# Graph attention layer on one core: the step of the rows with many neighbors moved to the last position, its stores and square roots rearranged

**Trace summary.** One profiled execution on the slowest core, in us unless ns is written; L12 is line 12 of the kernel. 1 busy time (PEld: TensorE's weight loads), 2 busy tenths in 40 slices (PEclk: granted clock), 3 DMA queues, 4 the chain that ended last, 5 costly groups with the idle time before them and its releaser, 6 DMA issues.

```text
span 297.2 us, 4767 instructions
## 1 busy us (share of the span) xinstructions
PE 253.8 (85%) x1548; PEld 217.4 (73%) x1548; DVE 222.8 (75%) x286; ACT 158.5 (53%) x452; POOL 162.8 (55%) x192
## 2 busy tenths in 40 slices
PE   2999999959598998998989999987899296999830
PEld 1444478949497997887989999885899295999820
DVE  0798908659999999999999999898885499841110
ACT  1055345530779877868865666534765155066510
POOL 6400047777575776866767887787777720011121
PEclk9999999757599999999999999997999989799985
DMA  7999964999998953353454354736440500000000
GB/s 239 345 400 405 396 204 163 350 343 377 375 316 281 328 177 91 120 158 94 137 160 123 116 149 131 264 89 183 127 131 15 152 23 0 20 18 20 1 6 31
DMA packets 31097, 52.45 MB, mean 176 GB/s; under 512 B 6905, under 2 KB 12669, under 8 KB 30955
## 3 DMA queue, kind: packets, MB, share of 16 engines
q1 hardware_dynamic: 17816, 27.41, 27.6%
q0 software_dynamic: 10528, 19.98, 22.3%
q10 hardware_dynamic: 2726, 4.73, 4.2%
HBM read 60.70 MB, written 6.42 MB: 226 GB/s over the span
## 4 chain that ended last, share of the span: by engine, by line
PE 33%; DVE 26%; issue 20%; POOL 15%; DMA 3%; ACT 1%; POOLq 1%; DVEq 0%; ACTq 0%
PE psum L571 10%; POOL gath L449 9%; DVE sc L1113 6%; DVE prod L1102 6%; DVE idx L1031 5%; PE psum L586 5%; POOL adj_ring L449 4%; PE psum L636 4%; PE psum L618 4%; PE psum L649 3%; PE psum L559 3%; DVE pv L1158 3%; DMA xt<-in_x_t_dram 2%; PE psum L595 1%; PE psum L626 1%
## 5 line engine op out<-in xcount | busy, mean ns | idle before, releaser
L449 POOL DMA_INDIRECT gath<-kv_table,idx x112 | 117.8, 1052 | 66.8 <-issue 55.0
L636 PE MATMUL psum<-h_t,w 128*128 128x128 f32 x544 | 67.4, 276 | 0.9 <-ACT h_t L914 0.9
L636 PEld LDWEIGHTS psum<-h_t,w 128*128 128x128 f32 x544 | 65.0, 192 | 2.5 <-ACT h_t L914 1.1
L649 PE MATMUL psum<-w,hid 128*128 128x256 f32 x272 | 63.7, 388 | 2.5 <-ACT hid L861 2.4
L649 PEld LDWEIGHTS psum<-w,hid 128*128 128x128 f32 x272 | 51.4, 194 | 9.9 <-ACT hid L861 3.2
L618 PE MATMUL psum<-eye,pv 128*128 128x128 f32 x288 | 40.5, 303 | 11.1 <-DVE pv L1158 11.1
L618 PEld LDWEIGHTS psum<-eye,pv 128*128 128x128 f32 x288 | 37.5, 159 | 13.2 <-issue 9.2
L817 ACT ACTIVATE squares<-adj_ring,minus_half 128x2048 f16<-128x2048 int32 x16 | 31.9, 1996 | 21.9 <-DVE gath L1024 18.1
L861 ACT ACTIVATE hid<-psum,b_fold 128x128 f32<-128x128 f32 x136 | 38.8, 369 | 7.6 <-PE psum L636 7.1
L1113 DVE TENSOR_REDUCE sc<-prod 128x64 f32<-128x2048 f32 x17 | 38.9, 2286 | 0.6
L1158 DVE TENSOR_TENSOR pv<-gath,psum 128x2048 f32<-128x2048 f32 x16 | 36.6, 2287 | 1.5
(11 more groups left out here) (138 smaller groups left out, 291.6 us busy)
## 6 DMA issues: line engine op xcount, KB each, us to landing
adj_ring<-in_adj_dram SPq DMA_DIRECT2D x64, 256.0 KB, 9.7
kv_table<-gath ACTq DMA_DIRECT2D x16, 256.0 KB, 5.5
gath<-kv_table SPq DMA_DIRECT2D x13, 256.0 KB, 3.3
w<-in_w_dram SPq DMA_DIRECT2D x2, 1024.0 KB, 7.2
out_dram<-outs SPq DMA_DIRECT2D x15, 128.0 KB, 2.6
gath<-kv_table,idx POOLq DMA_INDIRECT x112, 3.9
xt<-in_x_t_dram SPq DMA_DIRECT2D x3, 512.0 KB, 9.3
wkvq<-in_w_kvq_dram SPq DMA_DIRECT2D x1, 512.0 KB, 4.5
```

Of the source, the lines that this page charges most:

```text
L449: pool.indirect_dma_start(dst, None, table, bass.IndirectOffsetOnAxis(ap=ids, axis=0), bounds_check=N - 1, oob_is_err=False).then_inc(done ...
L636: last = mm(bank[FF1_BANK + f // HALF_FB][:, bass.ts(f % HALF_FB, P)], w1[:, k, bass.ts(f, P)], h1_t[:, k], start=f % HALF_FB == 0 and k = ...
L649: last = mm(dst, hid[:, f], w2[:, f], start=False, stop=f == FB - 1, skip_group_check=True)
```

**Timings so far.**

| what | value |
|---|---|
| median of 3 runs | 301.06 us (298.34 to 302.53) |
| profiled execution: time, span | 298.94 us, 297.2 us |
| TensorE matmul busy | 253.8 us (85%) |
| VectorE busy | 222.8 us (75%) |
| ScalarE busy | 158.5 us (53%) |
| GpSimd busy | 162.8 us (55%) |
| 112 gathers on GpSimd | 117.8 us busy, 1052 ns each |
| mean granted TensorE clock | 0.927 |

**Task.**

```python
mask = adj + eye(n)
q, k, v = (h @ Wq.T + bq), (h @ Wk.T + bk), (h @ Wv.T + bv)        # split into 8 heads
scores = where(mask == 0, -1e9, einsum('nhd,mhd->hnm', q, k) / sqrt(32))
ctx = einsum('hnm,mhd->nhd', softmax(scores), v).reshape(n, 256)
h1 = layer_norm(h + ctx @ Wo.T + bo, ln1_g, ln1_b)
ff = relu(h1 @ W1.T + b1) @ W2.T + b2                              # 256 -> 1024 -> 256
out = layer_norm(h1 + ff, ln2_g, ln2_b)                            # eps 1e-5 in both
```

**Modification.**

- The long rows go to position 16, the last one; the last tile is at position 15.
- All sixteen tiles are stored by plain DMAs; only the long rows are scattered, once, after all plain stores have landed. Before, the tile behind the long rows was scattered too, with the indices of its long rows put out of bounds, after the scatter of the long rows had landed.
- GpSimd computes the roots in steps 1 to 8 only. From step 9 on, ScalarE computes a guess, exp(-0.5 ln(var + eps)), and VectorE refines it by one Newton step of three small operations. VectorE's wait for the guess stands in the middle of its step, ahead of the softmax sums (at the long position between the two halves of the products).
- TensorE, at the last position, runs the feed-forward layers of position 15 whole before it sums the slots of the long rows; ScalarE has an order of its own for the last steps.
- ScalarE's copy of the row means of x moves from ahead of step 0 into it.

```diff
@@ -41,7 +41,8 @@
 OUT_RING = 3
 EARLY = 6
 FIRST = 4
-LONG = 15
+LONG = 16
+POOL_ROOTS = 8
 ITEMS = T + 1
 BEHIND = {0: (6,), 1: (7, 8), 2: (9, 10), 3: (11,), 4: (12,), 5: (13,), 6: (14,), 7: (15,)}
 SCANNED_BY = 8
@@ -122,6 +123,10 @@
         var_eps = sb("var_eps", [P, 2, 2])
         rstd = sb("rstd", [P, 2, 2])
         minus_mean = sb("minus_mean", [P, 2, 2])
+        eps = sb("eps", [P, 1])
+        log_var = sb("log_var", [P, 2, 2])
+        guess = sb("guess", [P, 2, 2])
+        newton = sb("newton", [P, 2, 2, 2])
         x_mean = sb("x_mean", [P, T])
         sum2 = sb("sum2", [P, 1])
         sumsq = sb("sumsq", [P, 2, 2])
...
@@ -398,7 +405,7 @@
             def fast():
                 for r in range(OUT_RING):
                     sp.wait_ge(stored[r], 16 * stores_of(r, LONG))
-                sp.wait_ge(long_stored, 16 * (ITEMS - LONG))
+                sp.wait_ge(long_stored, 16)
 
             def dense():
                 fast()
@@ -428,11 +435,12 @@
             g.memset(table_end[:], float(N)).then_inc(pool_consts, 1)
             g.memset(run[:].rearrange("p a n -> p (a n)"), 0.0).then_inc(pool_consts, 1)
             g.memset(long_x[:], 0.0).then_inc(pool_consts, 1)
+            g.memset(eps[:], EPS).then_inc(pool_consts, 1)
             g.iota(codes[:, :, SLOTS], [[-P, T]], base=N, channel_multiplier=-1,
                    allow_small_or_imprecise_dtypes=True).then_inc(pool_consts, 1)
             g.iota(own_no[:], [[P, T]], base=0, channel_multiplier=1,
                    allow_small_or_imprecise_dtypes=True).then_inc(pool_consts, 1)
-            pool.wait_ge(pool_consts, 11)
+            pool.wait_ge(pool_consts, 12)
             g.affine_select(out=eye[:], in_=eye[:], compare_op=ALU.not_equal, fill=1.0,
                             base=0, pattern=[[-1, P]], channel_multiplier=1).then_inc(pool_consts, 1)
             g.affine_select(out=not_eye[:], in_=ones[:], compare_op=ALU.not_equal, fill=0.0,
@@ -492,16 +500,11 @@
                     rows_of(long_gath[1][:, s], kv_table, rest_ids[:, s:s + 1], long_gathered[1])
                 rows_of(long_gath[1][:, SELF], kv_table, long_ids[:, SLOTS:SLOTS + 1], long_gathered[1])
 
-            def scatter(p):
-                wait_alone(pool, out_ready, p + 1)
-                if p == LONG:
-                    for r in range(OUT_RING):
-                        wait_alone(pool, stored[r], 16 * stores_of(r, LONG))
-                    ids, rows = long_ids[:, SLOTS:SLOTS + 1], long_out[:]
-                else:
-                    wait_alone(pool, long_stored, 16 * (p - LONG))
-                    ids, rows = plain_ids[:, p - LONG - 1:p - LONG], outs[:, p % OUT_RING]
-                pool.indirect_dma_start(out, bass.IndirectOffsetOnAxis(ap=ids, axis=0), rows, None,
+            def scatter():
+                wait_alone(pool, out_ready, LONG + 1)
+                for r in range(OUT_RING):
+                    wait_alone(pool, stored[r], 16 * stores_of(r, LONG))
+                pool.indirect_dma_start(out, bass.IndirectOffsetOnAxis(ap=long_ids[:, SLOTS:SLOTS + 1], axis=0), long_out[:], None,
                                         bounds_check=N - 1, oob_is_err=False).then_inc(long_stored, 16)
 
             pool.wait_ge(gath_zeroed, 2)
@@ -510,17 +513,14 @@
             for t in range(GATH_RING):
                 open_gather(t)
                 gather(t, range(NBRS))
-            for j in range(1, ITEMS + 3):
-                t = j + 2 if j < LONG - 2 else j + 1
-                if t < T and j != LONG - 2:
+            for j in range(1, LONG):
+                t = j + GATH_RING - 1
+                if t < T:
                     open_gather(t)
                     gather(t, range(FIRST))
-                    roots(j)
+                    if j <= POOL_ROOTS:
+                        roots(j)
                     gather(t, range(FIRST, NBRS))
-                else:
-                    roots(j)
-                if j > LONG + 3:
-                    scatter(j - 4)
                 if j == LONG - 5:
                     long_own()
                 elif j == LONG - 4:
@@ -529,8 +529,7 @@
                     long_first(range(4, 8))
                 elif j == LONG - 2:
                     long_rest()
-
-            scatter(ITEMS - 1)
+            scatter()
 
             def dense():
                 with pool.Fori(0, T) as t:
...
@@ -695,6 +694,15 @@
             for p in range(ITEMS + 1):
                 if p < ITEMS:
                     residual_1(p)
+                if p == LONG:
+                    for a in range(4):
+                        first_layer(p - 1, a)
+                    second_layer(p - 1)
+                    sum_slots(p)
+                    project(p)
+                    turn_norm(p)
+                    continue
+                if p < ITEMS:
                     sum_slots(p)
                 if p >= 1:
                     if p == 1:
@@ -837,8 +845,6 @@
                         last = af(xt[:, half_of_x, k], xt[:, half_of_x, k], ACT.Identity, bias=bo_cols[:, k:k + 1])
                     last.then_inc(x_biased, 1)
             check(EARLY - 1)
-            act.wait_ge(x_summed, 1)
-            af(x_mean[:], bank[TURN_BANK + 2][:, 0:T], ACT.Copy, scale=-1.0 / D).then_inc(x_mean_ready, 1)
 
             def ctx_copy(p):
                 act.wait_ge(ctx_summed, p + 1)
@@ -897,6 +903,21 @@
                 act.wait_ge(mean2_ready, p + 1)
                 row_squares(p, 1, rows, sumsq2_ready)
 
+            def norms_of(j):
+                return slice(0 if 1 <= j <= ITEMS else 1, 2 if j >= 3 else 1)
+
+            def guess_roots(j):
+                u, norms = j % 2, norms_of(j)
+                if j <= ITEMS:
+                    act.wait_ge(sumsq1_ready, j)
+                if j >= 3:
+                    act.wait_ge(sumsq2_ready, j - 2)
+                if j >= 3:
+                    act.wait_ge(rstd_ready, j - 2)
+                af(log_var[:, u, norms], sumsq[:, u, norms], ACT.Ln, bias=eps[:, 0:1], scale=1.0 / D).then_inc(log_ready, 1)
+                act.wait_ge(log_ready, j - POOL_ROOTS)
+                af(guess[:, u, norms], log_var[:, u, norms], ACT.Exp, scale=-0.5).then_inc(guess_ready, 1)
+
             def normalize(p):
                 u = (p + 1) % 2
                 act.wait_ge(rstd_ready, p + 1)
@@ -941,9 +962,8 @@
                 af(fault_sums[:, 0:2], bank[TURN_BANK][0:1, 0:2], ACT.Copy).then_inc(faults_copied, 1)
 
             act.wait_ge(h1_shift_ready, 1)
-            act.wait_ge(x_mean_ready, 1)
             act.wait_ge(q_done, T)
-            for j in range(ITEMS + 2):
+            for j in range(ITEMS):
                 if 0 <= j - 2 < ITEMS:
                     h1_copy(j - 2)
                 if j >= 3:
@@ -954,6 +974,8 @@
                     place_q(j + 1)
                 if 0 <= j - 1 < ITEMS:
                     spread_1(j - 1)
+                if j > POOL_ROOTS:
+                    guess_roots(j)
                 if j == 2:
                     act.wait_ge(b1_fold_ready, 1)
                 if j == SCANNED_BY + 1:
@@ -970,8 +992,12 @@
                 if 0 <= j - 2 < ITEMS:
                     relu(j - 2, 0)
                     relu(j - 2, 1)
-                if j < ITEMS:
+                if j < LONG:
                     exponent(j)
+                if j == 0:
+                    act.wait_ge(x_summed, 1)
+                    af(x_mean[:], bank[TURN_BANK + 2][:, 0:T], ACT.Copy, scale=-1.0 / D).then_inc(x_mean_ready, 1)
+                    act.wait_ge(x_mean_ready, 1)
                 if 0 <= j - 2 < ITEMS:
                     relu(j - 2, 2)
                     relu(j - 2, 3)
@@ -979,7 +1005,22 @@
                     normalize(j - 1)
                 for t in BEHIND.get(j, ()):
                     check(t)
-            spread_2(ITEMS - 1)
+            h1_copy(LONG - 1)
+            spread_2(LONG - 2)
+            for a in range(4):
+                relu(LONG - 1, a)
+            exponent(LONG)
+            spread_2(LONG - 1)
+            ctx_copy(LONG)
+            spread_1(LONG)
+            guess_roots(LONG + 1)
+            normalize(LONG)
+            h1_copy(LONG)
+            guess_roots(LONG + 2)
+            for a in range(4):
+                relu(LONG, a)
+            spread_2(LONG)
+            guess_roots(LONG + 3)
 
             def dense():
                 act.wait_ge(d_loaded, 48)
...
@@ -1167,6 +1208,23 @@
                 v.scalar_tensor_tensor(out=half[:], in0=bank[FF2_BANK + p % 2][:, 0:D], scalar=minus_mean[:, (p + 1) % 2, 1:2], in1=ln2[:, 0],
                                        op0=ALU.add, op1=ALU.mult).then_inc(half2, 1)
 
+            def roots(j):
+                u = j % 2
+                norms = slice(0 if j <= ITEMS else 1, 2 if j >= 3 else 1)
+                dve.wait_ge(guess_ready, j - POOL_ROOTS)
+                if j >= 3:
+                    dve.wait_ge(rstd_ready, j - 1)
+                if 3 <= j <= ITEMS + 2:
```

(30 more changed lines are left out.)

**Estimate beforehand.** It took TensorE and VectorE, nearly full in the middle, as the bound, VectorE waiting on roots queued behind GpSimd's gathers. Terms -7.5 + 3.4 - 2.9 - 4.2 + 0.4 - 0.5 = -11.3, with small gains -12: 289.0 us, range 284.5 to 295.0.

**Effect.** The kernel now needs 1.5% less time.

| | before | after |
|---|---|---|
| median, 4 runs each | 301.61 us | 294.88 us (294.38 to 296.35) |
| profiled execution: time, span | 298.94, 297.2 us | 294.42, 292.7 us |
| start of the products of position 8 | 150.10 us | 150.26 us |
| start of the products of position 16 | 253.05 us | 240.56 us |
| end of the last weighing | 265.08 us | 262.69 us |

The ratio is 0.9853, 95% interval 0.9803 to 0.9902: 1.5% faster. It compares only executions in the faster of two states that executions fall into, so it is not the quotient of the two medians (0.978). The forecast was 289, with a range of 284.5 to 295.0; the median lies at its very edge. The way was right, and 12 us were forecast where the ratio gives 4.4 and the two profiled spans 4.5.

What follows compares the result with a forecast made beforehand.

Steps and rivals of the forecast that it cites:

- Most of VectorE's waits in the middle go, and the last weighing comes 7.5 us earlier: Middle, positions 8 to 14: with roots off GpSimd's gather queue, most of VectorE's 13.3 us of waits go; about -7.5 us.
- now hides behind the long weighing: Tail, TensorE: the second layer of the position before no longer delays turning the last normalized rows; part of the -2.9 us.
- The long sum adds 3.4 us to the tail: Tail: the last position now needs the long transpose-sum, 5.35 us instead of 1.9; +3.4 us.
- The turning of the last rows gains 2.9 us: Tail: from spread to turning of the last normalized rows, about 3.3 us instead of 6.2; -2.9 us.
- One scatter gains 4.2 us: Tail: the second scatter, issued 4.2 us after the first because it waited for its landing, goes; -4.2 us.
- The log root costs 0.4 us at the end: Very end: a log root costs about 0.4 us over GpSimd's root; +0.4 us.
- ScalarE's earlier start in the ramp gains 0.5: Ramp: ScalarE's earlier start gives perhaps 0.5 us; -0.5 us.
- The strongest way to a slower end: Ln and Exp swap ScalarE's tables every step, VectorE stalls some 3 us in eight steps and tail; about 307 us; slower 0.04.
- the small gains without a place: Gains the prediction could not place, taking its sum from -11.3 to -12 us.

**Why the prediction had the way right and the size wrong.**

The main cause of the gain: work that had to wait behind something in GpSimd's order no longer does. Before, one square root, ready to be made at 224.7 us, stood behind twelve gathers and came at 235.5, so that position 14 took 16.6 us on VectorE, from the start of its products to that of the next; and the first of two scatters stood behind the last root, so that the two ran one after the other in the tail. In the changed kernel position 14 took 9.95 us, which gives 6.6 of the 7.6 us by which it was ahead at position 15. The log roots alone, put into the kernel before, remove both waits: position 14 took 11.9 us, the end behind the last root 6.2 us instead of 9.7, and that kernel took 290.75 us, a ratio of 0.9738, more than the whole change gave (0.9853), though the intervals just touch. The new position of the long rows with all roots back on GpSimd removes the first wait too (10.8 us), and the single scatter the second, so the parts do not add up; and the new order on ScalarE gave part of the gain back: the exponent of the long rows came 5.0 us after its scores were ready.

- **Most of VectorE's waits in the middle go, and the last weighing comes 7.5 us earlier.** It came 2.6 us earlier (112.43 us after position 8's start instead of 114.98). For the waits that it counted the term was of the right size: the products of position 15 began 7.6 us earlier (78.3 us after position 8's instead of 86.0). But from there to the end of the last weighing it took 34.1 us, where before it took 29.0. With the exponent moved ahead, and nothing else, it took 29.1, and the weighing came 5.9 us earlier than before. What the term left out is the next point.
- **The feed-forward layer of position 15 "now hides behind the long weighing".** This is the step that failed. I counted it as a saving on TensorE and did not follow it on ScalarE. There the relus of that layer stand ahead of the exponent of the long rows, which is ready 5 us before. So the long weighing hid behind the layer, not the layer behind the weighing: VectorE idled 5.4 us, TensorE 3.4. The change with the exponent moved ahead of the relus took 289.87 us, a ratio of 0.9703 (0.9608 to 0.9797), 1.5% less than the change as it is, and the intervals do not overlap.
- **The clock of TensorE.** It is the second term that the sum lacks. A hole of 3.4 us and one of 2.9 us in TensorE's work were each followed by a stretch at a granted clock of 0.50, which is 1.2 GHz of 2.4. The last first layer took 6.67 us instead of 3.84, the long sum 5.35 instead of 3.66. With the holes filled by idle transposes and no other change, both were back at full speed (3.84 and 3.68), 4.5 us less from the last products to the end by the traces; the ratio was 0.9754 (0.9650 to 0.9858), whose interval overlaps that of the change. Only the 2.8 us of the layer were missing in the sum, since the 5.35 us that it took for the long sum held the half clock already. The Trainium skill, page "TensorE: Matmul & The Clock Gate", section "Part 1: The HAM clock gate (the "warmup" mystery)", says that the gate knows only half and full rate, by how busy TensorE has lately been; the trace agrees: its windows show just the two, 0.50 and 1.00, where they don't straddle a change.
- **The long sum adds 3.4 us to the tail.** The size was that of the trace (5.35 against 1.9 us), and so it was measured. But 1.7 of it was the half clock, already in the kernel before (mean clock 0.68 over that sum), behind a hole of 2.4 us; at full clock the sum takes 3.66 us. What the sum did not count is that it started 1.2 us behind the end of the weighing before, and 0.1 us behind it now, a gain of 1.1 us.
- **The turning of the last rows gains 2.9 us.** Right, and somewhat more (3.3): from the start of the spread to the turning it took 2.9 us (269.83 to 272.73) instead of 6.2. The hole that this leaves in TensorE is the one that then slowed the first layer, so the gain was about given back.
- **One scatter gains 4.2 us.** Nearly right: doing it twice in the changed kernel cost 3.0 us by the ratios and 3.3 between the issues, as the first one landed in 2.4 us there and in 3.3 before. But it was not this part of the change alone that could give it; in the kernel before with log roots and nothing else the first scatter went 7.3 us ahead of the second, and the second no longer waited for it.
- **The log root costs 0.4 us at the end, ScalarE's earlier start in the ramp gains 0.5.** From the end of the squares to rstd the log way takes 1.15 us, the pow way 1.2 us for one norm and 1.45 for two, so it costs nothing. The ramp gained nothing that can be seen: position 8's products began at 150.26 us against 150.10.
- **The strongest way to a slower end** was that Ln and Exp swap ScalarE's tables. They did not: a Ln takes 0.29 us and the Exp behind it 0.20. The Trainium skill, page "ScalarE: Activation LUTs", section "Table sets: the hidden batching unit", says that one table set holds both. The trace agrees: it has a single table load, at the start, where the kernel loads that set.

By the traces, 12 us were forecast and 4.5 came. Up to the end of the last weighing 5 us are missing, those of the late exponent. Behind it 3.3 were forecast and 2.1 came: the clock in the last layer took 2.8, the earlier start of the long sum gave back 1.1, and the rest is in small differences of the other terms. The last 1.2, the ramp's 0.5 and the small gains without a place, did not come. Without the late exponent and with the second hole filled the kernel took 286.28 us at a ratio of 0.9612, and its span was 284.7 us, 12.5 less than before.

Open: whether the roots on GpSimd cost the changed kernel anything. With them back it took 297.12 us (0.9912), and the interval overlaps with that of the change. That they cost nothing in the middle is shown by one trace, in which the end came 2.7 us later, 0.9 of it in the landing of the last scatter. Whether the change would be best with its parts combined otherwise (log roots, long rows at the old position, one scatter) was not tried. Why the clock fell behind some holes and not behind another is open too.

**What to carry to other kernels.**

When work is reordered so that a long piece on one engine hides behind another, follow the piece through every in-order engine that serves it: a small operation that another engine needs now (an exponent, a root, a scatter) must not stand in program order behind operations that wait for the piece. Two parts of a change may remove the same wait, so time each part alone before crediting it. And price a hole in TensorE's work with what follows it: here holes of 2.4 to 3.4 us cost 1.4 to 2.8 us more behind them, though one of 2.6 us cost nothing.

**What the runs showed of the hardware.**

- The clock fell not in the hole but behind it. In the changed kernel TensorE had nothing from 259.5 to 262.8 at a granted clock of 1.00, and ran at 0.50 from 263.5 to 266.2, when it was full of work again. The loss is not the same behind like holes: the same layer behind a hole of about 2.9 us took 6.67 us in the changed kernel, where the clock stayed at 0.50 for 6.8 us (273.2 to 280.0), and 5.28 in the one with the exponent moved, where it stayed there for 3.4 us (270.8 to 274.2).
- A hole of 2.6 us did no harm: with the log roots alone put into the kernel before, TensorE had nothing from 236.6 to 239.2, and the granted clock was 1.00 from there to 247.2. Behind the next hole, 243.9 to 246.7, it fell to 0.50, and the long sum took 5.35 us.
- 24 transposes of the identity, 2.78 us of otherwise useless work in the hole, kept the clock at 1.00 and shortened the layer behind them from 5.28 us to 3.84.
- Most gathers take 1.0 us on GpSimd, and the next starts 1.3 us after the start of the one before (mean of 112: 1052 ns before, 1034 ns in the changed kernel); a root between gathers takes 0.19 + 0.71 us. Here the place in the queue cost 10 us, the root itself 1.
- A scatter of up to 128 rows that waits for another to land starts 3.3 us (changed kernel with the scatter done twice) to 4.2 us (before) behind it; the first landed in 2.4 us in the one and in 3.3 in the other.
